# A four-layer graph network in one program: spreading two groups of loads, and splitting weights between turned units

## The chip, the core and the metric

The kernel runs on one core of a Trainium2 chip. The core has five engines: TensorE (PE) multiplies matrices, VectorE (DVE), ScalarE (ACT) and GpSimd (POOL) work on tiles in SBUF and PSUM, SyncE (SP) issues transfers; each runs its own list of instructions and waits on semaphores. The metric is the device time of one execution in microseconds. The kernel before took 2573.33 us (median of 3 runs, 2572.87 to 2573.92).

## The reference

1250 nodes with 1024 features each, 20,000 edges. Four residual layers, each on h = relu(layernorm(x)):

```python
h = jnp.maximum(_layernorm(x), 0.0)
x = x + h @ W.T + bias                      # W: edge weights scattered to (dst, src)   -> x1
h = jnp.maximum(_layernorm(x), 0.0)         # two SAGE layers on the mean of the neighbours
g = relu(h @ W_self0 + mean(h) @ W_neigh0 + b0)
x = x + g @ W_self1 + mean(g) @ W_neigh1 + b1                                    # -> x2
h = jnp.maximum(_layernorm(x), 0.0)         # GCN
x = x + relu(norm_adjacency @ (h @ W) + b)                                       # -> x3
h = jnp.maximum(_layernorm(x), 0.0)         # relational layer and a gate
u = h @ root + bias + sum(mean_r(h) @ weight[r] for r in range(8))
z = concatenate([u, h]) @ w_gate + b_gate
x = x + tanh(u) * z + h * (1.0 - z)
```

## The kernel before, in words

**Tiles and blocks.** The nodes lie in 10 tiles of up to 128 rows (the last has 98). Every 1024 x 1024 weight is used in two halves of 512 columns; such a half is a block of the list BLOCKS: the edge weights, self0, neigh0, self1, neigh1, gcn (two halves each), 16 relation blocks (REL is the first group of these), root (ROOT), gate_x (GATE_X) and gate_u (GATE_U). A group is one block times one node tile: 8 k tiles, and for each k three products, since fp32 operands are held as a high and a low part (hT_hi, hT_lo for the turned activations; wide for the weights): hi x hi, hi x lo, lo x hi. A group has four parts of two k tiles. In most blocks the first two groups are interleaved, so that k tiles 0 to 3 serve both before tiles 4 to 7 are needed; in gate_u they are not.

**Weights.** SyncE loads a k tile into raw (load_wide), ScalarE writes its high part (split_wide_hi, line 969), VectorE the low one (split_wide_lo, line 1564). There are 12 slots. Tiles 0 to 3 of a block are loaded and split one block ahead; tiles 4 to 7 are loaded while the last group of the block before gives up its slots, and split at the start of their own block. weight_prep(place) says which tiles are split in which part of which group.

**Turned units.** At the start of a layer TensorE transposes the activations, by 128 features and by a chunk of 4, 3 and 3 node tiles: a unit (turn). ScalarE copies the unit to hT_hi (turn_hi, line 961), VectorE writes the rest to hT_lo (turn_lo, line 1555). There are three banks for units, so that a fourth is turned once the first has been taken. TURN_AT puts the 8 units of chunk 0 in the first group: four in part 0, two in part 1, two in part 2.

**Sums over neighbours** (sums, sum_counts). For one destination tile d, TensorE multiplies counts, a matrix of edge counts, with the node results: two halves of 20 products. The counts lie in two tables in DRAM (atab), which GpSimd fills by scatters. For each d SyncE loads 640 KB into counts_raw and 640 KB into land, and VectorE adds them (line 1622). The counts_raw load of d waits for the sums of d - 2 (line 694), the land load for the addition of d - 1 (line 699). In the sums behind neigh0 (a = 0) SyncE also loads the first halves of x1 into y_raw (load_x1, line 707), which self1's results are added to.

**acc** holds the ten node tiles of the running sum. In the relations it is filled with the last layer's bias b3, each tile by a load of 512 KB that repeats one row (line 798); the relations' edge sums are first added to it 83 groups behind REL (add_edges, which waits for acc_init).

**gate_u.** The units of u are turned in, while for each group a second chain runs: SyncE loads x3 and a gate_x result into rings of 4, ScalarE makes relu and tanh (gate_terms), GpSimd adds three times, VectorE finishes the tile (final), SyncE stores it and reloads the ring. Between these SyncE loads k tiles 4 to 7 of gate_u's second half.

The order of every engine's work is written out in loops over groups and parts; nothing reorders it.

Of the kernel before, what the change touches and what calls it, by code (L numbers as in the profile page):

```python
# [17 lines left out]
TILES = -(-NODES // P)  # L18
# [89 lines left out]
PARTS = 4  # L108
# [92 lines left out]
def weight_prep(place):  # L201

    group, part = divmod(place, PARTS)
    q, n = divmod(group, TILES)
    if 2 <= n < 6 and part == 2 and q + 1 < len(BLOCKS):
        return [KF * (q + 1) + n - 2]
    if n == 0 and 2 < q < len(BLOCKS) and group not in SUMS_AT:
        return [KF * q + k for k in (([], [4], [5, 6], [7]) if q in PAIRED else ([4], [5, 6], [7], []))[part]]
    return []
# [18 lines left out]
ADD_COUNTS_AT = [(8, 9), (5, 8), (5, 8)]  # L228
LAST_ROWS = EDGE_COLS - P

FILL = 4

LAST_FILL, TURN_FILL = 14, 6


def weights_at(group):
    return [j for part in range(PARTS) for j in weight_prep(PARTS * group + part)]


def staged(group):
# [4 lines left out]
def build(nc, x, src, dst, etype, eweight, b0, self0, neigh0, b10, self1, neigh1, b11, gcn, b2, rel,  # L247
# [19 lines left out]
    def all_rows(bias, width=P):  # L267
        return bias.rearrange("(o f) -> o f", o=1).to_broadcast((width, FEATURES))

    ctx = ExitStack()  # L270
    with ctx:
# [266 lines left out]
        acc_init = sem("acc_init")  # L538
# [95 lines left out]
        def _(sp):  # L634
# [80 lines left out]
            def sums(a):  # L715
                if a == 2:
                    sp.wait_ge(y0_lo, TILES * 3)
                    for n in range(REST_SLOTS):
                        load_x2(n)
                for d in range(2, TILES + 2):  # L720
                    if d < TILES:
                        load_counts(a, d)
                    if a == 0 and d == 3:
                        sp.wait_ge(y0_lo, TILES)
                        for n in range(TILES):
                            sp.wait_ge(*stored_by(0, n))
                            load_x1(n, 0)
                    if a == 1:
                        store_tile(1, x2, d - 2, acc_done, ACC_NO["sum", 1, 2 * (d - 2) + 1])
                    if a == 2:  # L730
                        store_tile(2, x3, d - 2, tail_done, d - 1)
                        if d + 2 < TILES:
                            load_x2(d + 2)
                if a == 0:
                    sp.wait_ge(counts_ready, TILES)
                    sp.dma_start(land_rows[:, :], all_rows(b11)).then_inc(b11_in, 16)
# [23 lines left out]
            for group in range(EDGE_GROUPS, GATE_U + 1):  # L760
                q, n = divmod(group, TILES)
                name, _, half = BLOCKS[q]
                if group in SUMS_AT:
                    sums(SUMS_AT[group])
                if n == 0 and group > EDGE_GROUPS:
                    for k in range(4):
                        load_wide(KF * (q + 1) + k)
                if group == TO_STORED:
                    sp.wait_ge(edges_placed, 1)
                    sp.dma_start(to_tab, to_i[0:1, :]).then_inc(to_stored, 16)  # L770
                if group == INV_STORED:
                    sp.wait_ge(inv_ready, 1)
                    inv_rows = inv_tab.rearrange("(p c) o -> p (c o)", p=P + 1)
                    sp.dma_start(inv_rows[0:1, :], rel_inv[0:1, :]).then_inc(inv_stored, 16)
                    sp.dma_start(inv_rows[1:P + 1, :], rel_inv[:, :]).then_inc(inv_stored, 16)
                if LAYER_AT[2] < group <= LAYER_AT[2] + TILES:
                    sp.wait_ge(acc_done, ACC_NO["group", group - 1])
                    load_x1((group - 1) % TILES, 1)
                if name in Y_OF and half and n in COUNTS_AT[Y_OF[name]]:
                    load_counts(Y_OF[name], COUNTS_AT[Y_OF[name]].index(n))  # L780
                if name == "gcn" and half and n == 3:
                    sp.wait_ge(y0_lo, TILES * 2 + 2)
                    sp.dma_start(bias_rows[:, :], all_rows(b2)).then_inc(bias_in, 16)
                if group == REL:
                    sp.wait_ge(tail_done, TILES)
                    for i in range(TABLES):
                        sp.wait_ge(added["a"][i], landed(i, QUADS))
                    sp.wait_ge(edges_put, 16 * USED_COLS)
                    sp.dma_start(code_r[:, :], edge_tab[0:P * EDGE_TILES].rearrange("(p c) o -> p (c o)", p=P)).then_inc(code_in, 16)
                    sp.dma_start(to_r[:, :], to_tab).then_inc(code_in, 16)  # L790
                    sp.dma_start(tile_to[:, :], to_tab.to_broadcast((P, PAIRS))).then_inc(code_in, 16)
                if n == TILES - 1 and q >= 2:
                    for k in range(4, KF):
                        load_wide(KF * (q + 1) + k)
                if group == REL + 6:
                    sp.wait_ge(turned, 5 * UNITS)
                    for i in range(TILES):
                        sp.dma_start(acc[:, i, :], all_rows(b3)).then_inc(acc_init, 16)
                if group > REL and not ROOT < group <= GATE_X:
                    store_stage(group - 1)  # L800

# [106 lines left out]
        def _(act):  # L908
# [49 lines left out]
            def turn_hi(t, c, f):  # L958
                unit = UNITS * t + KF * c + f
                act.wait_ge(turned, unit + 1)  # L960
                nc.scalar.activation(hT_hi[:, f, START[c]:START[c] + WIDTH[c]], turn_bank[unit % 3][:, 0:WIDTH[c]],  # L961
                                     ACT.Copy).then_inc(turned_hi, 1)

            def split_wide_hi(j):
                if j < EDGE_TABLE_TILES:
                    act.wait_ge(raw_summed, j + 1)
                else:
                    act.wait_ge(raw_in[slot(j)], 16 * slot_uses(j))
                nc.scalar.activation(wide_of(j, 0), raw_of(j), ACT.Copy).then_inc(wide_hi, 1)  # L969
# [131 lines left out]
                    split_msg_hi(i)  # L1101

            for i in range(2 * TILES):
                for j in weights_at(GATE_U + i):
                    split_wide_hi(j)
                for p in range(PARTS * (GATE_U + i), PARTS * (GATE_U + i + 1)):
                    for t, c, f in TURN_AT.get(p, ()):
                        turn_hi(t, c, f)
                gate_terms(i)


# [225 lines left out]
        def _(dve):  # L1337
# [504 lines left out]
                    split_wide_lo(j)  # L1842

            for i in range(2 * TILES):
                for j in weights_at(GATE_U + i):
                    split_wide_lo(j)
                for p in range(PARTS * (GATE_U + i), PARTS * (GATE_U + i + 1)):
                    for t, c, f in TURN_AT.get(p, ()):
                        turn_lo(t, c, f)
                if i:  # L1850
                    final(i - 1)
            final(2 * TILES - 1)
# [23 lines left out]
```

## Time and profile before

| | |
|---|---|
| median of 3 runs | 2573.33 us (2572.87 to 2573.92) |
| profiled execution | 2575.24 us, span 2573.5 us, mean granted clock 0.992 |
| TensorE busy | 2502.0 us, 97% of the span |
| VectorE, ScalarE, GpSimd busy | 48%, 33%, 52% |
| chain that ended last | PE 86%, POOL 7%, issue 3%, DVE 2%, DMA 2% |
| transfers | 331.77 MB, mean 129 GB/s |

The profile shows one execution; its own time is 1.9 us above the median. Times in rows are us from the start of the span. A product of 512 columns starts every 0.23 us at the full clock; its row is longer, since products overlap. Line numbers are those of the kernel before.

### The profile page before, as it was taken

Reading aid. Unit: us, or ns where it says so; the run is one execution under the profiler, and the core shown is the slowest. Engines: PE = TensorE matmul, PEld = TensorE weight load, DVE = VectorE, ACT = ScalarE, POOL = GpSimd, SP = SyncE. Lnnn points to the kernel's source line nnn. Section 1 sums busy time; section 2 is a strip of 40 time slices with the busy share of each in tenths; the row PEclk is TensorE's granted clock in tenths of the full one; section 3 lists DMA queues with packets and bytes.
Section 4 is the critical chain, followed back from the end, with each engine's and each line's share of the span. In section 5 each row is a group of like instructions: output and inputs, shape, how many; then the busy total and the mean of one; then the engine's idle time right before and its main releaser. Section 6 shows DMA issues by size and latency. Waiting matters only on the chain.

```text
span 2573.5 us, 32332 instructions
## 1 busy us (share of the span) xinstructions
PE 2502.0 (97%) x11778; PEld 1981.4 (77%) x11778; DVE 1229.0 (48%) x2254; ACT 861.9 (33%) x1724; POOL 1350.3 (52%) x1078
## 2 busy tenths in 40 slices
PE   7779999999999999999999999999999999999999
PEld 3348687887888878888788888888888887888877
DVE  7785867233341452374010100345444455777676
ACT  4551320211212123213121111333333335788742
POOL 6888888888777200000777400344344444666467
PEclk9889999999999999999999999999999999999999
DMA  6654532455322351372432222455555555667644
GB/s 217 174 124 58 130 33 34 65 128 128 53 54 64 105 177 47 114 247 83 143 110 85 81 77 81 151 165 164 163 163 164 166 161 160 192 205 225 174 151 138
DMA packets 186527, 331.77 MB, mean 129 GB/s; under 512 B 73080, under 2 KB 73960, under 8 KB 186374
## 3 DMA queue, kind: packets, MB, share of 16 engines
q1 hardware_dynamic: 102038, 236.92, 27.6%
q0 software_dynamic: 84160, 92.80, 18.2%
q8 instruction: 91, 1.49, 0.3%
q14 instruction: 62, 0.51, 0.1%
q10 hardware_dynamic: 176, 0.06, 0.0%
HBM read 241.10 MB, written 88.56 MB: 128 GB/s over the span
## 4 chain that ended last, share of the span: by engine, by line
PE 86%; POOL 7%; issue 3%; DVE 2%; DMA 2%; ACT 0%; SPq 0%; DVEq 0%; POOLq 0%
PE bank L1115 86%; POOL wtab L856 7%; DMA raw<-in_L_gnn_weight 0%; DVE acc L1610 0%; DMA wtab<-wsum,idx 0%; DMA land<-atab 0%; DVE partial L1538 0%; DVE wide L1564 0%; DVE hT_lo L1555 0%; DMA ytab<-stage 0%; DMA msg<-ytab,row_r 0%; ACT hT_hi L961 0%; DMA raw<-wtab 0%; DVE same L1437 0%; ACT wide L969 0%
## 5 line engine op out<-in xcount | busy, mean ns | idle before, releaser
L1115 PE MATMUL bank<-wide,hT_hi 128*128 128x512 f32 (+1 forms) x5440 | 1696.9, 393 | 11.0 <-DVE wide L1564 8.7
L1115 PEld LDWEIGHTS bank<-wide,hT_hi 128*128 128x128 f32 (+1 forms) x5440 | 999.0, 186 | 243.1 <-issue 6.0
L1115 PE MATMUL bank<-wide,hT_lo 128*128 128x512 f32 (+1 forms) x2720 | 1063.2, 391 | 0.0
L891 POOL DMA_INDIRECT msg<-ytab,row_r x352 | 390.4, 1109 | 587.7 <-DVE split L1715 338.3
L1115 PEld LDWEIGHTS bank<-wide,hT_lo 128*128 128x128 f32 (+1 forms) x2720 | 504.4, 185 | 117.7
L1564 DVE TENSOR_TENSOR wide<-raw,wide 128x512 fp32r<-128x512 f32 x272 | 186.5, 705 | 495.8 <-ACT wide L969 495.4
L981 ACT ACTIVATE stage<-bank 128x512 f32<-128x512 f32 (+1 forms) x180 | 107.4, 597 | 664.8 <-PE bank L1115 656.2
L856 POOL DMA_INDIRECT atab<-cnt_a,idx x157 | 267.8, 1706 | 47.9 <-issue 46.9
L1715 DVE SCALAR_TENSOR_TENSOR split<-msg,inv_r,split 128x512 fp32r<-128x512 f32 x352 | 261.4, 749 | 41.6 <-ACT one_hot L1033 33.0
L1698 DVE TENSOR_TENSOR acc<-bank,acc 128x512 f32 x176 | 121.6, 691 | 292.3 <-PE bank L1115 290.2
L856 POOL DMA_INDIRECT wtab<-wsum,idx x132 | 217.1, 1645 | 54.2 <-issue 39.0
L969 ACT ACTIVATE wide<-raw 128x512 fp32r<-128x512 f32 x272 | 163.8, 623 | 232.2 <-DMA raw<-in_L_gnn_W_neigh 101.2
L880 POOL DMA_INDIRECT inv_r<-inv_tab,inv_at x176 | 173.5, 986 | 95.8 <-issue 56.2
L1115 PE MATMUL bank<-split,one_hot 128*128 128x512 f32 x704 | 217.6, 396 | 0.8 <-DVE split L1715 0.8
L870 POOL DMA_INDIRECT edge_tab<-edge_code,edge_pos x157 | 161.9, 1031 | 50.5 <-issue 50.5
L875 POOL IOTA iota_ri<- 128x128 int32 x1 | 0.2, 230 | 326.4 <-DVE acc L1644 326.4
L1115 PEld LDWEIGHTS bank<-split,one_hot 128*128 128x128 f32 x704 | 132.0, 188 | 31.1 <-DVE split L1715 1.2
L1115 PE MATMUL bank<-hT_lo,counts 128*128 128x512 f32 (+1 forms) x600 | 144.4, 395 | 3.0 <-DVE counts L1622 3.0
L1115 PE MATMUL bank<-hT_hi,counts 128*128 128x512 f32 (+1 forms) x600 | 142.7, 392 | 0.0
L1115 PEld LDWEIGHTS bank<-hT_lo,counts 128*128 128x128 f32 (+1 forms) x600 | 112.2, 187 | 30.9 <-issue 4.2
L1115 PEld LDWEIGHTS bank<-hT_hi,counts 128*128 128x128 f32 (+1 forms) x600 | 111.2, 185 | 26.5
L1555 DVE TENSOR_TENSOR hT_lo<-bank,hT_hi 128x512 fp32r<-128x512 f32 (+2 forms) x144 | 81.3, 588 | 105.2 <-ACT hT_hi L961 104.9
(202 smaller groups left out, 1861.5 us busy)
## 6 DMA issues: line engine op xcount, KB each, us to landing
ytab<-stage SPq DMA_DIRECT2D x144, 256.0 KB, 2.5
raw<-in_L_gnn_weight SPq DMA_DIRECT2D x128, 256.0 KB, 5.2
counts_raw<-atab SPq DMA_DIRECT2D x30, 640.0 KB, 4.2
land<-atab SPq DMA_DIRECT2D x30, 640.0 KB, 6.1
x<-acc SPq DMA_DIRECT2D x27, 512.0 KB, 5.4
atab<-zeros SPq DMA_DIRECT2D x20, 640.0 KB
wtab<-zeros SPq DMA_DIRECT2D x2, 4096.0 KB, 18.2
raw<-wtab SPq DMA_DIRECT2D x32, 256.0 KB, 3.9
```

The lines of the kernel that those rows point to most:

```text
L856: pool.indirect_dma_start(out=tabs[j], out_offset=bass.IndirectOffsetOnAxis(ap=idx[:, m, t:t + 1], axis=0), in_=val[:, t - first_col:t - f ...
L870: pool.indirect_dma_start(out=edge_tab, out_offset=bass.IndirectOffsetOnAxis(ap=edge_pos[:, t:t + 1], axis=0), in_=edge_code[:, t:t + 1], ...
L875: pool.iota(iota_ri[:, :], pattern=[[1, P]], base=1, channel_multiplier=0).then_inc(lanes_ready, 1)
L880: pool.indirect_dma_start(out=inv_r[:, t:t + 1], out_offset=None, in_=inv_tab, in_offset=bass.IndirectOffsetOnAxis(ap=inv_at[:, t:t + 1], ...
L891: pool.indirect_dma_start(out=msg[:, i % MSG_SLOTS, :], out_offset=None, in_=ytab[half], in_offset=bass.IndirectOffsetOnAxis(ap=row_r[:, t ...
L969: nc.scalar.activation(wide_of(j, 0), raw_of(j), ACT.Copy).then_inc(wide_hi, 1)
L981: nc.scalar.activation(stage[0:r, i % STAGE_SLOTS, :], bank[0:r, :], ACT.Copy).then_inc(evicted, 1)
L1115: return nc.tensor.matmul(o, l, r, start=start, stop=stop, **kw)
L1555: V.tensor_tensor(hT_lo[:, f, cols], turn_bank[unit % 3][:, 0:WIDTH[c]], hT_hi[:, f, cols].bitcast(FP32), ALU.subtract).then_inc(turned_lo, 1)
L1564: V.tensor_tensor(wide_of(j, 1), raw_of(j), wide_of(j, 0).bitcast(FP32), ALU.subtract).then_inc(wide_lo, 1)
L1698: V.tensor_tensor(into, banks[6 + pair % 2][:, :], into, ALU.add).then_inc(acc_step, 1)
L1715: V.scalar_tensor_tensor(out=split[:, at_slot, 1, :], in0=msg[:, i % MSG_SLOTS, :], scalar=inv_r[:, t:t + 1], in1=split[:, at_slot, 0, :]. ...
```

## The change

Three edits. In the sums behind neigh0 the ten x1 loads, so far all in step d = 3, are spread over steps 5 to 11 by the table X1_AT. The ten loads of b3, so far all at group REL + 6, go out one in each of the groups REL + 10 to REL + 19. In gate_u the splits of weight tiles follow the turned units of the same part, where so far all splits of a group stood ahead of its units.

```diff
--- before.py
+++ after.py
@@ -228,15 +228,13 @@
 ADD_COUNTS_AT = [(8, 9), (5, 8), (5, 8)]
 LAST_ROWS = EDGE_COLS - P
 
+X1_AT = {5: [0], 6: [1], 7: [2, 3], 8: [4, 5], 9: [6, 7], 10: [8], 11: [9]}
+
 
 
 FILL = 4
 
 LAST_FILL, TURN_FILL = 14, 6
-
-
-def weights_at(group):
-    return [j for part in range(PARTS) for j in weight_prep(PARTS * group + part)]
 
 
 def staged(group):
@@ -720,9 +718,10 @@
                 for d in range(2, TILES + 2):
                     if d < TILES:
                         load_counts(a, d)
-                    if a == 0 and d == 3:
+                    if a == 0 and d >= 5:
+
                         sp.wait_ge(y0_lo, TILES)
-                        for n in range(TILES):
+                        for n in X1_AT[d]:
                             sp.wait_ge(*stored_by(0, n))
                             load_x1(n, 0)
                     if a == 1:
@@ -792,10 +791,9 @@
                 if n == TILES - 1 and q >= 2:
                     for k in range(4, KF):
                         load_wide(KF * (q + 1) + k)
-                if group == REL + 6:
+                if REL + TILES <= group < REL + 2 * TILES:
                     sp.wait_ge(turned, 5 * UNITS)
-                    for i in range(TILES):
-                        sp.dma_start(acc[:, i, :], all_rows(b3)).then_inc(acc_init, 16)
+                    sp.dma_start(acc[:, n, :], all_rows(b3)).then_inc(acc_init, 16)
                 if group > REL and not ROOT < group <= GATE_X:
                     store_stage(group - 1)
 
@@ -1101,11 +1099,11 @@
                     split_msg_hi(i)
 
             for i in range(2 * TILES):
-                for j in weights_at(GATE_U + i):
-                    split_wide_hi(j)
                 for p in range(PARTS * (GATE_U + i), PARTS * (GATE_U + i + 1)):
                     for t, c, f in TURN_AT.get(p, ()):
                         turn_hi(t, c, f)
+                    for j in weight_prep(p):
+                        split_wide_hi(j)
                 gate_terms(i)
 
 
@@ -1842,11 +1840,11 @@
                     split_wide_lo(j)
 
             for i in range(2 * TILES):
-                for j in weights_at(GATE_U + i):
-                    split_wide_lo(j)
                 for p in range(PARTS * (GATE_U + i), PARTS * (GATE_U + i + 1)):
                     for t, c, f in TURN_AT.get(p, ()):
                         turn_lo(t, c, f)
+                    for j in weight_prep(p):
+                        split_wide_lo(j)
                 if i:
                     final(i - 1)
             final(2 * TILES - 1)
```

SyncE's list in the sums behind neigh0, before, at step d = 3 (y_raw<-x is x1, ISA is a wait, TENSOR_LOAD reads a count to wait for):

```order
L695 DMA counts_raw<-atab 128x1280
L660 TENSOR_LOAD quads_to
L660 ISA x2
L700 DMA land<-atab 128x1280
L707 DMA y_raw<-x 128x512 x9
L707 DMA y_raw<-x 98x512
L660 TENSOR_LOAD quads_to
L660 ISA x2
```

And after, at step d = 7:

```order
L693 DMA counts_raw<-atab 128x1280
L658 TENSOR_LOAD quads_to
L658 ISA x2
L698 DMA land<-atab 128x1280
L705 DMA y_raw<-x 128x512 x2
L658 TENSOR_LOAD quads_to
L658 ISA x2
L693 DMA counts_raw<-atab 128x1280
```

The ten x1 loads have left step 3; here two of them stand behind the land load, and behind those of steps 5 to 9 there are 1, 1, 2, 2 and 4.

SyncE's list in the relations, before, from the stores of the first groups on (ytab<-stage stores a group, raw<- loads weights, acc<-in_L_gnn_bias is b3):

```order
L741 DMA ytab<-stage 128x512 x5
L798 DMA acc<-in_L_gnn_bias 128x1024 x10
L741 DMA ytab<-stage 128x512 x3
L679 DMA raw<-in_L_gnn_weight 128x512 x4
L741 DMA ytab<-stage 128x512
L679 DMA raw<-in_L_gnn_weight 128x512 x4
```

And after:

```order
L740 DMA ytab<-stage 128x512 x8
L677 DMA raw<-in_L_gnn_weight 128x512 x4
L740 DMA ytab<-stage 128x512
L677 DMA raw<-in_L_gnn_weight 128x512 x4
L796 DMA acc<-in_L_gnn_bias 128x1024
L740 DMA ytab<-stage 98x512
L796 DMA acc<-in_L_gnn_bias 128x1024
L740 DMA ytab<-stage 128x512
```

The b3 loads stood between the fifth and the sixth store, ahead of eight weight loads; now the first stands behind those eight, and each next one between two stores.

ScalarE's list at the start of gate_u, before (stage<-bank takes the last two groups of gate_x):

```order
L981 ACTIVATE stage<-bank 128x512
L981 ACTIVATE stage<-bank 98x512
L969 ACTIVATE wide<-raw 128x512 x4
L961 ACTIVATE hT_hi<-bank 128x512 x8
L1040 ACTIVATE h_rows<-x_rows,shift,scale 128x512
L1042 ACT_TABLE_LOAD
```

And after:

```order
L979 ACTIVATE stage<-bank 128x512
L979 ACTIVATE stage<-bank 98x512
L959 ACTIVATE hT_hi<-bank 128x512 x4
L967 ACTIVATE wide<-raw 128x512
L959 ACTIVATE hT_hi<-bank 128x512 x2
L967 ACTIVATE wide<-raw 128x512 x2
L959 ACTIVATE hT_hi<-bank 128x512 x2
L967 ACTIVATE wide<-raw 128x512
L1038 ACTIVATE h_rows<-x_rows,shift,scale 128x512
L1040 ACT_TABLE_LOAD
```

Four units now stand ahead of the first split, and the other splits stand between pairs of units. VectorE's list moves in the same way: wide x4, hT_lo x8 has become hT_lo x4, wide, hT_lo x2, wide x2, hT_lo x2, wide. In the groups behind it one split moves past two or three units on both engines. TensorE's and GpSimd's lists are unchanged.

## Rows read from the trace of the kernel before

**Rows 1.** Waits of TensorE: engine, line, waited for: us in total, times, longest.

```profile
PE bank L1115 <- DVE hT_lo L1555: 7.6, 11, 3.0
```

**Rows 2.** Chain that ended last: start, us, what.

```profile
570.98 9.60 DMA land<-atab
```

**Rows 3.** Timeline of TensorE, sums behind neigh0: start, us, instructions [idle before].

```profile
560.54 4.75 PE L1115 MATMUL bank<-hT_lo,counts 128*128 128x512 f32 x20
...
570.41 4.81 PE L1115 MATMUL bank<-hT_lo,counts 128*128 128x512 f32 x20 [0.52 <-DVE counts L1622]
...
582.31 6.40 PE L1115 MATMUL bank<-hT_lo,counts 128*128 128x512 f32 x20 [2.49 <-DVE counts L1622]
...
593.14 4.75 PE L1115 MATMUL bank<-hT_lo,counts 128*128 128x512 f32 x20
...
611.52 4.75 PE L1115 MATMUL bank<-hT_lo,counts 128*128 128x512 f32 x20
```

**Rows 4.** Windows: us, busy of PE PEld DVE ACT POOL, PEclk, DMA share, GB/s.

```profile
582.30:586.00 3.70, 3.69 (x9) 2.93 (x10) 1.13 (x2) 1.58 (x2) 3.09 (x3) 0.54 0.91 263
2449.47:2453.73 4.26, 4.26 (x19) 3.58 (x19) 1.83 (x3) 0.76 (x2) 0.00 (x0) 0.60 0.77 283
```

**Rows 5.** Timeline of SyncE's queue, sums behind neigh0.

```profile
561.76 0.32 SPq L700 DMA_DIRECT2D land<-atab  x1
562.18 5.68 SPq L707 DMA_DIRECT2D y_raw<-x  x10
...
603.55 0.32 SPq L700 DMA_DIRECT2D land<-atab  x1
```

**Rows 6.** Timeline of VectorE, sums behind neigh0.

```profile
568.77 1.49 DVE L1622 TENSOR_TENSOR counts<-counts_raw,land 128x1280 fp32r<-128x1280 f32 x1 [2.69 <-DMA land<-atab]
...
609.43 1.49 DVE L1622 TENSOR_TENSOR counts<-counts_raw,land 128x1280 fp32r<-128x1280 f32 x1 [1.55 <-DMA land<-atab]
```

**Rows 7.** Waits of TensorE, 1240 to 2130 us.

```profile
PE bank L1115 <- DVE wide L1564: 1.9, 2, 1.4
```

**Rows 8.** SyncE's b3 loads; landing of line 679's loads, 1225:1245, then 1280:1310.

```profile
1215.96 7.42 SPq L798 DMA_DIRECT2D acc<-in_L_gnn_bias  x10
...
DMA to landing us min/median/max: 9.6/10.5/11.0
...
DMA to landing us min/median/max: 2.6/4.7/5.3
```

**Rows 9.** Timeline of TensorE, start of gate_u.

```profile
2444.96 1.47 PE L1115 MATMUL bank<-ident,acc 128*128 128x128 f32 x12
...
2449.47 1.00 PE L1115 MATMUL bank<-ident,acc 128*128 128x128 f32 x4 [3.03 <-DVE hT_lo L1555]
...
2458.79 0.61 PE L1115 MATMUL bank<-wide,hT_hi 128*128 128x512 f32 x2
```

**Rows 10.** Timeline of ScalarE, then of VectorE, start of gate_u.

```profile
2445.65 2.18 ACT L969 ACTIVATE wide<-raw 128x512 fp32r<-128x512 f32 x4
...
2446.31 2.50 DVE L1564 TENSOR_TENSOR wide<-raw,wide 128x512 fp32r<-128x512 f32 x4 [7.17 <-ACT wide L969]
```

**Rows 11.** Timeline of TensorE, then of VectorE, start of self1.

```profile
639.08 1.47 PE L1115 MATMUL bank<-ident,acc 128*128 128x128 f32 x12
...
641.10 0.66 PE L1115 MATMUL bank<-ident,acc 128*128 128x128 f32 x4 [0.54 <-DVE hT_lo L1555]
...
648.87 0.62 PE L1115 MATMUL bank<-wide,hT_hi 128*128 128x512 f32 x2
...
646.51 1.29 DVE L1555 TENSOR_TENSOR hT_lo<-bank,hT_hi 128x512 fp32r<-128x512 f32 x2 [0.97 <-ACT hT_hi L961]
```

**Rows 12.** Boundary of gate_u's halves: SyncE's queue, VectorE, TensorE.

```profile
2509.45 1.94 SPq L679 DMA_DIRECT2D raw<-in_L_gnn_w_gate  x4
...
2517.02 1.30 DVE L1564 TENSOR_TENSOR wide<-raw,wide 128x512 fp32r<-128x512 f32 x2 [0.73 <-ACT wide L969]
...
2517.77 0.73 PE L1115 MATMUL bank<-wide,hT_hi 128*128 128x512 f32 x2
```

## The prediction

> **What bounds the kernel now.** I read the page first: TensorE is busy for 97% of the span and carries 86% of the chain that ended last, so only time in which TensorE stands still or runs at its lower clock can be won. Then I read who TensorE waited for. The entry for hT_lo has 7.6 us in eleven waits, the longest 3.0 [rows 1]; those for counts and wide come up below in their own rows. The edits touch three places, and the chain of waits names a transfer at the first of them: a land load of 9.60 us from 570.98 [rows 2].
>
> *Place A, the sums behind neigh0.* One step d is two halves of 20 products. From 593.14 to 611.52 two steps pass, so an undisturbed step takes 9.19 us. From 560.54 to 593.14, three steps, 32.60 us pass instead of 27.57: 5.03 us too many [rows 3]. They split into 0.52 of waiting plus 0.16 of other delay before 570.41 (9.87 - 9.19 = 0.68), 2.71 up to 582.31, and 1.64 behind it, where nothing is waited for but the granted clock is 0.54, half speed, from 582.3 to 586.0 [rows 3, 4]. The stretch before had TensorE idle for 2.49 us [rows 3]. The ten x1 loads, 256 KB each, go out from 562.18 on, behind the land load of 561.76 [rows 5]; that one has landed by 568.77, after 7.0 us, when VectorE's addition can start, against 5.9 us (603.55 to 609.43) where no x1 load is under way, and the next takes 9.60 [rows 2, 5, 6].
>
> *Place B, the first boundary inside the relations.* The ten b3 loads (512 KB each) go out in 7.42 us from 1215.96, and the eight weight loads of 1225 to 1245 then land after 9.6 to 11.0 us. At the next boundary, without them, the same loads land after 2.6 to 5.3 us [rows 8]. TensorE waits 1.9 us for wide in two pieces, and these are its only waits for wide between 1240 and 2130 [rows 7].
>
> *Place C, the start of gate_u.* TensorE turns three units of u from 2444.96, then stands still for 3.03 us until 2449.47 [rows 9]: ScalarE splits four weight tiles (2.18 us from 2445.65) before it copies the first turned unit, and VectorE does the same (2.50 us from 2446.31) [rows 10]. From 2449.47 to 2453.73 the clock is 0.60 [rows 4]. Group 0 of gate_u with its eight turned units ends at 2458.79, 13.83 us after the turning began [rows 9].
>
> **The change part by part.** No instruction is added or taken away, and the order on TensorE and on GpSimd is the same; on SyncE loads move, on ScalarE and VectorE splits.
>
> *A.* With no x1 load until step 5, the land loads of steps 3 and 4 have only their counts load beside them. The stalls at 570.41 and 582.31 go and the half-speed stretch with them: 5.03 us. What may come instead: steps 5 to 9 now have 1, 1, 2, 2 and 4 x1 loads right behind their land load (the loads of d = 10 and 11 wait for nothing, so they follow step 9's). The room there: the addition of step 7 starts at 609.43, takes 1.49, ends at 610.92, and TensorE takes it up at 611.52 [rows 3, 6]: 0.60 us. Ten loads behind a land load cost it 7.0 - 5.9 = 1.1 us [rows 5, 6]; so one to four of them cost between nothing and 1.1, the first 0.6 of it unseen, and three steps lose between 0 and 3 x (1.1 - 0.6) = 1.5 us. I take 0.4, near the low end, since 0.5 MB is a fifth of what the burst put there. A comes to 4.6 us (3.5 to 5.0). In the Trainium skill, "DMA: Bandwidth & Descriptors", section "Queues, rings and completion order", descriptors of one queue are consumed in ring order, so that a load issued later would take nothing from one issued before; the row of 561.76 against that of 603.55 speaks for a little loss all the same, though one pair of landings is thin evidence. By that rule A would be 5.0 and the whole sum 0.4 larger. The x1 tiles are wanted only once the first self1 group is done, at 648.87 [rows 11]; the last of them goes out about a step after 611.52, near 621, so 28 us earlier. If that cover failed, ScalarE and VectorE would take self1 late and TensorE would wait for a bank.
>
> *B.* The b3 loads now follow one by one, each group adding 512 KB beside one 256 KB store. The weight loads of the first boundary have the channel to themselves, as at the second [rows 8], and 1.9 us go [rows 7]. At the second boundary the tenth b3 load goes out right behind k tiles 4 to 7. Landings of 9.6 to 11.0 us cost TensorE 1.9 us in all, so the room reaches to some 9 us; 5.3 us plus 1.1, what a far larger burst cost a load ahead of it in A, stays inside. The tiles of acc are first added to 83 groups behind REL, the loads go out by group 19, and a group of 24 products takes 24 / 20 x 9.19 / 2 = 5.5 us: some 350 us of room. Bounds 1.4 to 1.9; I take 1.9, the row itself.
>
> *C.* The nearest row is the start of self1, where the same eight units are turned with no split between: from 639.08 to 648.87, 9.79 us for what takes 13.83 here [rows 9, 11]. Of the 4.04 us between them, 2.5 are the shorter wait (3.03 against 0.54 [rows 9, 11]) and 1.5 the clock. The four splits now stand between the units. Split 4 fits into idle time on both engines. Splits 5 and 6 take VectorE 1.25 us (2.50 / 4 each [rows 10]) where it had 0.97 us of idle time ahead of the last two units [rows 11]: these ended 646.51 + 1.29 - 639.08 = 8.72 us after the start and now slip by 0.28 to 9.00; split 7, 0.63 long, ends at about 9.65 with its release. TensorE wants k tile 7 three products of 0.23 ahead of the end, at 9.79 - 0.68 = 9.11: a new wait of 0.54 us. C gains 4.04 - 0.54 = 3.5 us (2.5, if the clock falls all the same, to 4.0). In the groups behind, one split moves past two or three turned units; those are wanted groups later, so nothing.
>
> The sum: 4.6 + 1.9 + 3.5 = 10.0 us. The profiled execution took 2575.24 us (span 2573.5), so it would take 2565.2. It lies 1.9 above the median of the runs, 2573.33; taken from that, the forecast is **2563.3 us**. Worst to best terms give 7.4 to 10.9 us.
>
> **The rivals.**
> *Gate given back (15%).* In gate_u's second half the weight tiles 4 to 7 stand on SyncE behind loads that wait for VectorE's results. They go out at 2509.45, VectorE splits the last two from 2517.02, and TensorE takes the third at 2517.77, just as the first of the two is done [rows 12]. If TensorE runs ahead and the chain of GpSimd, VectorE and SyncE does not, it waits here for all that it has won in C: 2563.3 + 3.5 = 2566.8, or 2568.3 with another 1.5 at half speed. For it: the rows show no slack at this place. Against it: each of GpSimd's first rounds begins with ScalarE's tanh, behind the turned units, which TensorE paces; then all moves together.
>
> *Small collisions in A (8%).* All three crowded steps lose their 0.5: 1.1 more than taken, 2564.4, a little more if the clock falls in one of them.
>
> *x1 was not the cause (4%).* Land was slowed by GpSimd's scatters, and A brings nothing: 2567.9. Against it: the scatters run on beside step 7, whose land load took 5.9.
>
> *Slower (3%).* The x1 pairs and the four of step 9 slow the next land load as the burst did: each of steps 7, 8, 9 pays 2.71 + 1.64 = 4.35 us, 13.1 in all. With 5.0, 1.9 and 3.5 gained that is +2.7: 2576.0. It decides from 3.5 us lost in a step, that is a land load near 9.5 us. Against it: 1.8 MB in 9.19 us is 195 GB/s; the burst had 3.8 MB.
>
> **How the numbers follow.** The forecast has 70%, the rivals 30%. Its own range is 2562 to 2565.5; with the first rivals taken in, 2561.5 to 2568.0. A difference of 0.2% (5.1 us) is about what a measurement of this kernel tells from none. Faster than 2568.2: the forecast, the collisions, and most of the other two, 92%; no change 5%; slower 3%.
>
> **What would show it.** A: steps from 560.54 on of 9.2 us each, land loads of 5 to 6.5 us in steps 3 and 4, clock 1.00 throughout; wrong, if TensorE waits for counts in steps 7 to 9. B: no wait for wide near 1240, weight loads landing in about 5 us. C: a wait near 0.5 us for hT_lo and perhaps one near 0.5 for wide at k tile 7, the group ending 10.3 us after its turning began, clock 1.00; wrong, if a wait for wide shows up at the start of gate_u's second half. The forecast as a whole is wrong if TensorE's idle and half-speed time shrinks by 10 us and the span doesn't, or if the first stall is merely moved.

## The result: 7.2 us faster, and the profile after

The changed kernel takes **2566.0 us** (median of 16 runs, 2563.6 to 2569.7), beside 2573.35 us of the kernel before (16 runs, 2569.4 to 2576.6). The ratio is 0.9972, with a 95% interval of 0.9966 to 0.9978: 7.2 us less (5.7 to 8.7). The forecast was 2563.3 us and a range of 2561.5 to 2568.0. The profiled execution took 2566.23 us with a span of 2564.5: 9.0 us under the span of the first profile, of which I had forecast 10.0.

The page of the changed kernel, the busy times and the chain by engine:

```profile
PE 2496.7 (97%) x11764; PEld 1978.2 (77%) x11778; DVE 1225.7 (48%) x2254; ACT 862.5 (34%) x1724; POOL 1346.1 (52%) x1078
...
PE 85%; POOL 7%; issue 2%; DVE 2%; DMA 2%; ACT 0%; SPq 0%; DVEq 0%; POOLq 0%
```

TensorE's share of the span is what it was, since only small stalls went.

**Place A.** TensorE's timeline after (start, us, instructions):

```profile
560.36 4.75 PE L1113 MATMUL bank<-hT_lo,counts 128*128 128x512 f32 x20
...
569.55 4.75 PE L1113 MATMUL bank<-hT_lo,counts 128*128 128x512 f32 x20
...
578.74 4.76 PE L1113 MATMUL bank<-hT_lo,counts 128*128 128x512 f32 x20
...
587.92 4.75 PE L1113 MATMUL bank<-hT_lo,counts 128*128 128x512 f32 x20
...
615.48 4.75 PE L1113 MATMUL bank<-hT_lo,counts 128*128 128x512 f32 x20
```

Every step takes 9.19 us and none has a wait, where [rows 3] had 0.52 and 2.49. SyncE's queue and VectorE's additions of the same stretch, and last the addition of step 4 in the kernel before:

```profile
570.77 0.32 SPq L698 DMA_DIRECT2D land<-atab  x1
...
598.33 0.32 SPq L698 DMA_DIRECT2D land<-atab  x1
598.74 0.86 SPq L705 DMA_DIRECT2D y_raw<-x  x2
...
576.85 1.49 DVE L1620 TENSOR_TENSOR counts<-counts_raw,land 128x1280 fp32r<-128x1280 f32 x1 [1.75 <-DMA land<-atab]
...
604.15 1.49 DVE L1620 TENSOR_TENSOR counts<-counts_raw,land 128x1280 fp32r<-128x1280 f32 x1 [1.50 <-DMA land<-atab]
...
580.67 1.49 DVE L1622 TENSOR_TENSOR counts<-counts_raw,land 128x1280 fp32r<-128x1280 f32 x1 [4.66 <-DMA land<-atab]
```

From the issue of a land load to its addition: 6.08 us for step 4 (9.69 before, from 570.98 [rows 2] to 580.67), and 5.82 us for step 7, with two x1 loads right behind it.

**Place B.** The entry of [rows 7] is gone: between 1240 and 2130 us TensorE waits for nothing. The b3 loads stand one to a group, and the weight loads of the first boundary land as fast as [rows 8] had it for the second; those of the second, with the tenth b3 load behind them, became slower, without a wait: up to 8.0 us, where I had allowed for 5.3 + 1.1 = 6.4. SyncE's first and last b3 load, then the landings of the weight loads of the first and of the second boundary:

```profile
1232.03 0.48 SPq L796 DMA_DIRECT2D acc<-in_L_gnn_bias  x1
...
1283.78 0.43 SPq L796 DMA_DIRECT2D acc<-in_L_gnn_bias  x1
...
DMA to landing us min/median/max: 2.8/4.9/5.4
...
DMA to landing us min/median/max: 2.8/6.8/8.0
```

**Place C.** TensorE's timeline at the start of gate_u:

```profile
2439.02 1.47 PE L1113 MATMUL bank<-ident,acc 128*128 128x128 f32 x12
2441.08 0.66 PE L1113 MATMUL bank<-ident,acc 128*128 128x128 f32 x4 [0.59 <-DVE hT_lo L1553]
...
2447.48 0.62 PE L1113 MATMUL bank<-wide,hT_hi 128*128 128x512 f32 x2
...
2448.66 0.70 PE L1113 MATMUL bank<-wide,hT_hi 128*128 128x512 f32 x2 [0.32 <-DVE wide L1562]
...
2449.43 0.62 PE L1113 MATMUL bank<-wide,hT_hi 128*128 128x512 f32 x2
```

The wait of 3.03 us [rows 9] is 0.59 long. The new wait stands at k tile 7. Its row says 0.32 us, but the tile's first product starts 1.18 us after that of k tile 6, where three products take 0.69; so the delay is 0.49 us, near the 0.54 that was forecast. The second group's first product comes 2449.43 - 2439.02 = 10.4 us after the turning began (13.83 before), where 10.3 was forecast. The windows of the two stretches of [rows 4] (PEclk is the number behind the counts) have the full clock:

```profile
582.30:586.00 3.70, 3.70 (x18) 3.02 (x17) 0.75 (x1) 0.00 (x0) 3.09 (x2) 1.00 0.85 235
2441.08:2445.00 3.92, 3.92 (x24) 3.41 (x25) 3.20 (x6) 2.72 (x6) 0.00 (x0) 1.00 0.95 343
```

**What is new.** TensorE waits for VectorE's counts in the two later sums, where the first profile had no such wait, and 0.17 us for wide at the start of gate_u's second half. First the waits of 880 to 1180 us, then that for wide of 2436 to 2560 us, the one at k tile 7 included (total, times, longest), then the row at the half's boundary:

```profile
PE bank L1113 <- DVE counts L1624: 0.6, 1, 0.6
PE bank L1113 <- DVE counts L1620: 0.5, 1, 0.5
...
PE bank L1113 <- DVE wide L1562: 0.5, 2, 0.3
...
2508.06 0.73 PE L1113 MATMUL bank<-wide,hT_hi 128*128 128x512 f32 x2 [0.17 <-DVE wide L1562]
```

**The 9.0 us by stretches.** I measured four stretches between marks on TensorE: A from step 0's first product of the sums behind neigh0 to self1's first turned unit; S the two later sums, from first product to the next turning; B from REL's turning to gate_u's; C from there to the last product of gate_u's first half. Sum of the changes: A 96.90 to 91.86, S 183.90 to 185.65, B 1274.66 to 1272.19, C 68.43 to 65.04, that is -5.04 + 1.75 - 2.47 - 3.39 = -9.15; the rest of the program gives +0.15.

### The profile page after: what moved, and what is told of

It is laid out like the page before. It is cut to its first block, busy times and chain, and to the rows that moved or that the text cites. A ratio compares the mean times of both kernels' runs of the same rounds, so it can differ in the third digit from the quotient of the medians.

```text
span 2564.5 us, 32324 instructions
## 1 busy us (share of the span) xinstructions
PE 2496.7 (97%) x11764; PEld 1978.2 (77%) x11778; DVE 1225.7 (48%) x2254; ACT 862.5 (34%) x1724; POOL 1346.1 (52%) x1078
## 4 chain that ended last, share of the span: by engine, by line
PE 85%; POOL 7%; issue 2%; DVE 2%; DMA 2%; ACT 0%; SPq 0%; DVEq 0%; POOLq 0%
PE bank L1113 85%; POOL wtab L854 7%; DMA wtab<-wsum,idx 1%; DMA land<-atab 1%; DVE acc L1608 0%; DVE partial L1536 0%; DVE hT_lo L1553 0%; DMA raw<-in_L_gnn_w_gate 0%; DVE wide L1562 0%; DMA ytab<-stage 0%; ACT hT_hi L959 0%; DMA msg<-ytab,row_r 0%; DVE counts L1620 0%; DMA raw<-wtab 0%; DVE same L1435 0%
```

## The experiments

The theory: three causes, each worth what its own stretch loses, and added up. The rival: the first profile is one draw. Its stalls hang on how transfers happen to meet, and what one execution lost is not what the median loses. All times stand in us; the table is worked out from the timelines, one profiled execution each (S is the sum of both later sums):

```
kernel                        A       S       B        C      span
before                        96.90  183.90  1274.66  68.43  2573.5
before again                  94.78  185.62  1273.05  68.44  2571.3
before + filling              98.70  184.72  1272.82  66.89  2573.2
before + filling, again       98.11  185.68  1272.24  66.89  2572.7
b3 alone                      93.32  185.30  1272.03  68.43  2567.8
gate_u's splits alone         95.54  185.74  1273.30  65.05  2570.0
x1 alone                      93.14  185.22  1273.74  66.89  2567.0
after                         91.86  185.65  1272.19  65.04  2564.5
after again                   92.97  184.61  1271.12  65.05  2563.7
after, x1 all late            91.97  186.15  1272.40  65.03  2564.2
  + even splits               92.07  185.62  1270.82  64.46  2562.5
  + even splits, again        92.05  185.63  1270.84  64.46  2562.4
after, x1 in two bursts       92.82  186.52  1271.00  65.01  2565.0
```

### x1 alone

```diff
+X1_AT = {5: [0], 6: [1], 7: [2, 3], 8: [4, 5], 9: [6, 7], 10: [8], 11: [9]}
...
-                    if a == 0 and d == 3:
+                    if a == 0 and d >= 5:
                         sp.wait_ge(y0_lo, TILES)
-                        for n in range(TILES):
+                        for n in X1_AT[d]:
```

> Only the x1 loads are spread; b3 and the gate as before. Theory T1 (each place costs in every execution what its profile showed): 5.0 us faster than before, and the profile shows ten steps of 9.19 us behind neigh0. Rival T2 (the stalls are drawn anew in each execution, and the profiled one of before had large ones; its time was 1.9 us above the median): 3 to 4 us faster. Sites B and C should again show a wait for wide near 1235 (1.9 us in the first profile) and one of 3.0 us for hT_lo at the start of gate_u with the clock at half speed behind it; by T2 they differ from those numbers by half a microsecond or more.

Measured: 2569.66 us (11 runs) beside 2574.04 (24 runs), ratio 0.9981 (0.9972 to 0.9990): 4.9 us less (2.6 to 7.2). (Here and below, "less" is worked out from the ratio; the medians themselves lie 4.4 us apart.) That interval holds both T1's 5.0 and T2's 3 to 4, so the time decides nothing; the profile does, as A loses 1.3 us where T1 had ten steps of 9.19. The stall at step 4 is gone, but a smaller one came: TensorE's timeline and the chain of waits at step 7, whose land load has two x1 loads right behind it:

```profile
605.98 4.81 PE L1117 MATMUL bank<-hT_lo,counts 128*128 128x512 f32 x20 [0.62 <-DVE counts L1624]
...
597.22 6.67 DMA land<-atab
```

That load needed 7.12 us to its addition, against 5.82 in the changed kernel's first profile. So the burst was the cause of the large stall. A smaller one comes in some executions: it costs this profile's A 1.3 us, where I had priced a step at 0 to 0.5.

The same profile has a surprise at the start of gate_u, which this kernel leaves as before. Timeline of TensorE, then the window behind the wait:

```profile
2444.70 0.66 PE L1117 MATMUL bank<-ident,acc 128*128 128x128 f32 x4 [3.03 <-DVE hT_lo L1557]
...
2444.70:2448.96 4.26, 4.26 (x26) 3.65 (x27) 2.95 (x5) 1.69 (x3) 0.00 (x0) 1.00 0.68 259
```

The same wait of 3.03 us as in [rows 9], but the granted clock stays at 1.00 where [rows 4] had 0.60, and C is 1.54 us shorter. Near 1238 TensorE waits 1.0 us for wide, where [rows 7] had 1.9. Both speak for T2.

### b3 alone

```diff
-                if group == REL + 6:
+                if REL + TILES <= group < REL + 2 * TILES:
                     sp.wait_ge(turned, 5 * UNITS)
-                    for i in range(TILES):
-                        sp.dma_start(acc[:, i, :], all_rows(b3)).then_inc(acc_init, 16)
+                    sp.dma_start(acc[:, n, :], all_rows(b3)).then_inc(acc_init, 16)
```

> Only the b3 loads are spread; x1 and the gate as before. T1: 1.9 us faster. T2: 0.5 to 1.5 us faster. Site A should show the stalls of before (5.03 us over three steps) by T1, another sum by T2.

Measured: 2571.65 us (11 runs), ratio 0.9988 (0.9979 to 0.9997): 3.1 us less (0.8 to 5.4), above both forecasts, with an interval that doesn't tell them apart. There is no wait for wide in the relations, and B is 1272.03. The burst of x1 loads is still in this kernel, and yet its profile lost only 1.4 us in A, as T2 had it ("another sum"). TensorE's timeline at step 4, then at gate_u's start, and the window behind that:

```profile
579.36 4.79 PE L1114 MATMUL bank<-hT_lo,counts 128*128 128x512 f32 x20 [1.25 <-DVE counts L1621]
...
2443.67 1.03 PE L1114 MATMUL bank<-ident,acc 128*128 128x128 f32 x4 [3.03 <-DVE hT_lo L1554]
...
2443.67:2447.93 4.26, 4.26 (x18) 3.58 (x19) 1.83 (x3) 0.75 (x2) 0.00 (x0) 0.60 0.78 277
```

The wait behind the same ten loads is 1.25 us here, where [rows 3] had 2.49, and the granted clock behind it is 1.00.

### gate_u's splits alone

```diff
             for i in range(2 * TILES):
-                for j in weights_at(GATE_U + i):
-                    split_wide_hi(j)
                 for p in range(PARTS * (GATE_U + i), PARTS * (GATE_U + i + 1)):
                     for t, c, f in TURN_AT.get(p, ()):
                         turn_hi(t, c, f)
+                    for j in weight_prep(p):
+                        split_wide_hi(j)
```

(and the same for VectorE's low parts)

> Only the splits of gate_u's weights stand between the turned units. T1: 3.5 us faster, less 0.3 for a wait at the start of gate_u's second half. T2: 2.5 to 3, since the 1.5 us at half speed need not come in every execution.

Measured: 2568.80 us (8 runs), ratio 0.9977 (0.9966 to 0.9987): 5.9 us less (3.3 to 8.8). That is more than either theory had (3.2, and 2.5 to 3), and both lie outside the interval, T1's just so; the profile, with 3.4 us less in C, doesn't say where the rest came from. C falls to 65.05, and A, left as before, shows a third size of stall: 1.75 us, with step 4's first half at 6.45 in place of 4.75 us. At the start of gate_u's second half it waits 0.53 us, where 0.3 was expected. Step 4:

```profile
581.10 6.45 PE L1115 MATMUL bank<-hT_lo,counts 128*128 128x512 f32 x20 [1.75 <-DVE counts L1622]
```

### All three, once more

The same source as the changed kernel, timed beside the three parts.

> The changed kernel once more, for its size beside the three parts on one chip and for a second profile. T1: 9 to 10 us faster, T2: 7.3 us faster, as in the first timing, and the sum of the three parts within 1 us of it. The waits for counts in the sums behind neigh1 and gcn (0.5 and 0.6 us in the first profile) stand at other steps or are missing, if they are chance landings.

Measured: 2565.43 us (5 runs), ratio 0.9962 (0.9949 to 0.9976): 9.8 us less (6.2 to 13.1). The three parts by themselves add up to 4.9 + 3.1 + 5.9 = 13.9, with intervals that allow 6.7 to 21.4. The sum lies 4.1 us off, where it was expected within 1 us; with such intervals nothing follows for or against adding up, and T1 and T2 both lie inside this kernel's own. The waits for counts in the later sums were 0.5 us behind neigh1 and 0.6 behind gcn in the first profile; here the first is missing and the second stands where it stood, 0.50 us long. In place A this second profile has a wait at step 7, where the first had none:

```profile
608.05 4.12 PE L1113 MATMUL bank<-hT_lo,counts 128*128 128x512 f32 x17 [0.59 <-DVE counts L1620]
```

### Is it the clock: filling the wait

Into the kernel before, ahead of gate_u's fourth turned unit, go eleven products whose result nobody reads.

```diff
+                    if (t, c, f) == (5, 0, 3):
+                        pe.wait_ge(wide_lo, split_no(KF * (group // TILES)))
+                        for _ in range(11):
+                            mm(banks[7][:, :], ident[:, :], wide_of(KF * (group // TILES), 0), True, True)
```

> The kernel before, with 11 products of 512 columns into a free bank ahead of the fourth turned unit of u, where TensorE otherwise stands still for 3.0 us. The wait stays, only TensorE's clock is acted on. Theory (the half-speed stretch behind the wait comes in some executions and not in others: it did in two of three profiles with this wait, costing 1.5 us): always clock 1.00 here, group 0 of gate_u ends 12.3 us after its turning began, median 0.5 to 1.5 us faster. Rival (the clock is not what lengthens the products there): no gain, products still 0.43 us apart.

Measured: 2575.61 us (11 runs) beside 2573.65 (19 runs), ratio 1.0009 (1.0000 to 1.0018): no gain, where 0.5 to 1.5 us were expected. A second timing, with this expectation:

> The kernel before with 11 filling products ahead of gate_u's fourth turned unit, timed a second time. If the filling only keeps the clock (theory), gate_u's stretch is 66.9 us in the profile and the ratio to the kernel before lies at 1.0 or down to 0.9994 (1.5 us in two of three executions is 1.0 us, 0.0004). Rival: the products cost time of their own somewhere that the profile's stretches don't show, and the ratio is again 1.0009 with an interval above 1.0.

It gave 2573.62 us (11 runs) beside 2573.71 (15 runs), ratio 0.9999 (0.9990 to 1.0008), as the theory has it; the cost of the first timing did not come again. TensorE's timeline in the first of the two:

```profile
2446.93 2.77 PE L1115 MATMUL bank<-wide,ident 128*128 128x512 f32 x11
2450.20 0.66 PE L1115 MATMUL bank<-ident,acc 128*128 128x128 f32 x4 [0.50 <-DVE hT_lo L1559]
```

In both profiles C is 66.89, exactly 1.54 us under 68.43: the unit is turned no sooner (4.50 us behind the first, as before), and what goes is the half-speed stretch. The 3.39 us of C are thus 1.85 us of order and 1.54 us of clock. "x1 alone" shows the same 66.89 with nothing filled in, so two profiles don't prove that the products kept the clock. The medians show no gain. Both profiles lost more in A than any other (6.8 and 6.2 us), so that their spans hide it. Row and window of TensorE at step 4 in the second one:

```profile
582.13 7.70 PE L1115 MATMUL bank<-hT_lo,counts 128*128 128x512 f32 x20 [3.00 <-DVE counts L1626]
...
582.13:585.83 3.70, 3.70 (x9) 2.93 (x10) 1.12 (x2) 1.58 (x2) 3.09 (x3) 0.50 0.75 207
```

Whether that is chance, or whether the longer program shifts something on the way, stays open. Nothing in it changed ahead of gate_u.

### The kernel before, once more

> The kernel before once more, for one more sample of its own stretches. Theory (the stall in the sums behind neigh0, and the half-speed stretch behind gate_u's turning, are drawn anew in each execution): this profile's stretch of step 0 to self1 lies anywhere between 93 and 99 us rather than at the 96.90 of the first profile, the relations at 1272.8 to 1274.7 us, and gate_u's stretch at one of two values, 68.4 (half speed behind the 3.0 us wait) or 66.9 us. Rival (each place costs a fixed time): 96.9, 1274.7 and 68.4 us again, to 0.3 us each.

One execution of 2573.11 us, span 2571.3, 2.2 under the first profile with nothing changed. A is 94.78, B 1273.05, and C again 68.44: the first two lie within the theory's ranges and away from the rival's fixed values, and C took the dear one of its two. Its wait for wide in B is 0.8 us, where [rows 7] had 1.9. That entry (1240 to 2130 us), then TensorE's timeline at step 4 and the window behind it, then the window at gate_u:

```profile
PE bank L1115 <- DVE wide L1564: 0.8, 1, 0.8
...
581.85 4.81 PE L1115 MATMUL bank<-hT_lo,counts 128*128 128x512 f32 x20 [2.70 <-DVE counts L1622]
...
581.85:585.55 3.70, 3.70 (x16) 3.08 (x17) 1.11 (x2) 1.58 (x2) 3.09 (x3) 1.00 0.83 231
...
2447.49:2451.75 4.26, 4.26 (x18) 3.60 (x19) 1.83 (x3) 0.75 (x2) 0.00 (x0) 0.60 0.75 254
```

A wait of 2.70 us, longer than the 2.49 of [rows 3], and no half speed behind it. The half speed alone, 1.6 us, is most of the 2.1 us by which A differs between two executions of one kernel.

### Are the x1 loads still in the way: all behind the last addition

```diff
-                    if a == 0 and d >= 5:
-
-                        sp.wait_ge(y0_lo, TILES)
-                        for n in X1_AT[d]:
-                            sp.wait_ge(*stored_by(0, n))
-                            load_x1(n, 0)
...
+                    sp.wait_ge(y0_lo, TILES)
+                    for n in range(TILES):
+                        sp.wait_ge(*stored_by(0, n))
+                        load_x1(n, 0)
```

The added lines stand once, behind the loop over d and its last wait.

> The changed kernel with all ten x1 loads behind the last land load has landed (after the wait for the last addition), so that none stands behind a land load. Theory (two x1 loads behind step 7's land load delay it past its room of 0.6 us, which the profiles of two of three kernels with the spread loads show as a wait of 0.6): ten steps of 9.19 us, no wait for counts behind neigh0, 0.5 to 1 us faster than the changed kernel, so 8 to 10 faster than before. Rival (those waits are chance landings, whatever stands behind): waits of about 0.6 us again at some step. A second rival: x1 comes too late for self1 at 643 and TensorE waits there for a bank.

Measured: 2565.35 us (6 runs), ratio 0.9967 (0.9955 to 0.9979). A is 91.97, and the waits of TensorE from 550 to 640 us hold only the turning:

```profile
PE bank L1111 <- DVE hT_lo L1551: 0.5, 1, 0.5
```

No wait for counts here, nor in the two profiles of the kernel with even splits below, which has x1 in the same place. From 640 to 860 us TensorE waits for nothing, so x1 does not come too late for self1. The 8.5 us less (5.4 to 11.6) lie in the theory's 8 to 10, but the 0.5 to 1 us over the changed kernel can't be seen against its ratios, 0.9972 and 0.9962.

### Two bursts of five

```diff
-X1_AT = {5: [0], 6: [1], 7: [2, 3], 8: [4, 5], 9: [6, 7], 10: [8], 11: [9]}
+X1_AT = {3: range(0, 5), 6: range(5, 10)}
...
-                    if a == 0 and d >= 5:
+                    if a == 0 and d in X1_AT:
```

> The changed kernel with the x1 loads in two bursts of five, behind the land loads of steps 3 and 6. Theory (what delays the next land load is the bytes of the burst still to be moved when it goes out, and beside it one's own land load by sharing): each burst costs the next step's land load about half of what ten cost, landing after 7 to 8 us, a wait of 0 to 1 us in steps 4 and 7, no half speed. Rival (any load behind a land load costs its full time at once): the land loads of steps 3 and 6 themselves land after 7 us or more and TensorE waits in these steps.

One execution, 2566.78 us. A is 92.82; there are two small waits for counts, 0.16 us at step 4, whose land load stands behind the first burst, and 0.36 us at step 6, whose load stands ahead of the second. TensorE's waits from 550 to 640 us:

```profile
PE bank L1113 <- DVE counts L1620: 0.5, 2, 0.4
```

So five loads at once nearly fit in this one execution: from issue to addition the load behind the first five needed 6.65 us and the one behind the second five 5.62, where the one behind ten needed 7.7 to 9.8. The theory had 7 to 8 us for both and so missed. The rival missed at step 3 (6.07 us, no wait) and came near at step 6, whose own load needed 6.85 us.

### What is left in gate_u

On top of the late x1 loads, tiles 4 and 5 are split in part 0 of gate_u's first group, 6 and 7 in part 1, and SyncE issues the second half's last weights ahead of the ring loads of its round.

```diff
+    if n == 0 and q == GATE_U // TILES:
+        return [KF * q + k for k in ([4, 5], [6, 7], [], [])[part]]
...
+                if j == TILES + 1:
+                    for k in range(4, KF):
+                        load_wide(KF * (len(BLOCKS) - 1) + k)
```

(The last three lines stood behind the ring loads and now stand ahead of them; the edit of the late x1 loads is as above.)

> As the run before, and at gate_u's start tiles 4 and 5 are split behind the first four turned units, 6 and 7 behind the next two; and the loads of the last weight tiles 4 to 7 go out ahead of the ring loads of that step. Theory: the waits for wide of 0.3 us at gate_u's k tile 7 and of 0.2 to 0.5 at its second half are both gone, 0.5 us faster than the run before, 9 to 10.5 faster than before. Rival: splitting two tiles in a row delays the next turned units, and a wait for hT_lo of 0.3 to 0.6 takes their place.

Measured: 2565.12 us (8 runs), ratio 0.9969 (0.9959 to 0.9980): 8.0 us less (5.1 to 10.6), where 9 to 10.5 were expected. And a second time:

> All x1 loads behind the wait for the last addition, gate_u's first tiles split evenly over k tiles 4 to 7, and the second half's last weights ahead of the ring loads, timed a second time beside the kernel before. Its profile had no wait left at k tile 7 and at the second half, 0.6 us under the changed kernel's stretch. Theory (the profile's stretches add up): 0.5 to 1.5 us less than the changed kernel, ratio 0.9958 to 0.9966. Rival (not to be told from the changed kernel): 0.9966 to 0.9972.

2564.19 us (5 runs), ratio 0.9966 (0.9952 to 0.9980). TensorE's waits of 2436 to 2560 us in the second:

```profile
PE bank L1113 <- DVE hT_lo L1553: 0.6, 1, 0.6
```

Both waits for wide are gone, the wait for hT_lo is the 0.59 us of the changed kernel, C is 64.46 in both profiles, and their spans are the shortest of all. Of the 0.6 us in C and the small waits of A, the timing tells nothing: the ratio lies on the edge between theory and rival, inside the changed kernel's interval. It beats the kernel before, and is not shown to beat the changed one.

## Why the prediction came out as it did

**Where.** Time was won at all three places, and the first profile has the signs that I had named: steps of 9.19 us, no wait for wide in the relations, a group end at 10.4 us, full clock. A sign against me, a wait for counts in steps 7 to 9, is missing there and stands in the second profile (0.59 us, step 7). The sign against me in C, a wait for wide at the start of gate_u's second half, did show, though only 0.17 us long. Each part alone is faster, with an interval that leaves 1.0 out.

**Place A, mis-sized.** I took 5.03 us as what the burst costs. Six profiles with the burst lose 5.0, 2.9, 1.4, 3.7, 6.8 and 6.2 us against ten undisturbed steps (91.88), 4.35 in the mean. What they share is the load behind the burst: from issue to addition 9.69, 9.17, 7.72, 8.33, 9.76 and 9.63 us, against 6.08 to 6.48 in the six profiles with no x1 load ahead of it. Half speed behind the wait, 1.64 us of my 5.03, came in four of the six.

**The collisions, mis-sized as well.** I took 0.4 us and gave "small collisions" 8%, with 1.5 us lost. The three profiles with the spread loads lost 0.0, 1.1 and 1.3 us, mean 0.8; two of three came near the rival's case. Whether the x1 loads make these is not settled: step 7's load needed 7.12 and 7.31 us in the two and 5.82 in the third, and 5.11 to 6.44 in nine profiles with no x1 load behind it, but it also needed 7.92 us in the first filled kernel, with no x1 load about (a wait of 1.43 us). So A is worth 4.35 - 0.8 = 3.6 us in the mean, where I had 4.6. Without the two filled kernels, which lost most, it would be 3.25 - 0.8 = 2.5. Of the price for a load *ahead* of the burst, 1.1 us, the six profiles leave less: 7.01, 6.25, 4.72, 6.37, 6.54 and 6.44 us against 5.47 to 5.73 in six others, 0.7 in the mean. In the Trainium skill, "DMA: Bandwidth & Descriptors", section "Queues, rings and completion order", the descriptors (the pieces of a transfer) are consumed in ring order on each of the transfer engines, though a later one may finish its write before an earlier one. The trace agrees with the order in the main: the load behind the ten loses 9.05 - 6.34 = 2.7 us in the mean, the one ahead of them 0.7. That it would lose nothing was my step from the rule, and the 0.7 speaks against it.

**Place B, right in the mean of the stretch, high for the wait it was read from.** 1.9 forecast; means 1273.30 (six with the burst) and 1271.49 (seven without): 1.8. But the waits for wide at this boundary were 1.9, 0.8, 0.9, 0.5, 1.4 and 1.0 us in the six, 1.1 in the mean, and none in the seven. So the row that I took whole was the dearest of six, and the agreement of 1.8 with 1.9 is partly luck: the stretches overlap (1272.24 to 1274.66 and 1270.82 to 1272.40), and other waits in them differ too. At the second boundary I priced the tenth b3 load at 1.1 us; the weight loads landed up to 2.7 us later than before (8.0 against 5.3), inside the room.

**Place C, right in the first profile, too large for the median.** 3.5 forecast, 3.39 seen, with a delay of 0.49 at k tile 7 where I had 0.54. But the half speed, 1.54 of it, came in three of the four profiles with the unfilled 3.03 us wait. Mean 68.05 - 65.04 = 3.0.

**The rivals.** Gate given back did not happen: 0.17 us at the boundary where the rival wanted 3.5, and 0 to 0.53 us in the four other profiles with splits in this order (the filled kernel, in the old order, waits there too, 0.36 and 0.17). That x1 was not the cause is ruled out by "x1 alone", and "slower" by every timing.

**What made the forecast 2.7 us too low** are two steps, either of which accounts for more than half of it (1.6 and 1.9 us). The terms read from one execution were too large for the mean: A 4.6 for 3.6 and C 3.5 for 3.0. And I took their sum from the *median* of the runs, though that execution lay 1.9 us above it. Its A, B and C lay 0.7, 1.4 and 0.4 us above the means of the profiles with the same loads and splits, so an execution above the median had dear stalls at all three places. Taken from the execution's own time, as the sum was made, 2575.2 - 10.0 = 2565.2 us, 0.8 under what was measured. The mean terms, 3.6 + 1.8 + 3.0 = 8.4 us, lie inside both intervals of the change (5.7 to 8.7 and 6.2 to 13.1), as do 7.7 us without the two filled kernels (2.5 + 2.2 + 3.0). They are means of three to seven single profiles that differ by microseconds, so they show the direction and not the tenth. The first profile was odd in a second place too: S was 183.90 there and 184.6 to 186.5 in the twelve others, changed or not. So the change is not needed for the waits for counts at 917.83 and 1148.40; "before again" has them too (0.50 and 0.69).

## What to carry to other kernels

A burst of large loads that nobody needs soon can cost the first transfer behind it (here 2.7 us in the mean), not the stage it serves; spread it, or put it behind the last wanted load, and look at how the next load lands. Before a sum from one profile is taken off a median, ask on which side of the median that execution lay, and count stalls that hang on meetings of transfers at a mean, not at the value seen. Where an engine copies for TensorE's first units, let it do that before any work whose result is wanted later.

## What the runs showed of the hardware

One wait may or may not be followed by half speed. Half speed is the lower of the clock's two levels, 1.2 of 2.4 GHz; a number between 0.50 and 1.00 is the mean of a stretch with both. Behind 3.03 us of standing still at gate_u the granted clock was 0.60 in three executions and 1.00 in one; in A it was 1.00 behind 2.70 us, 0.50 behind 3.00, 0.54 behind 2.49 and behind 3.10, 0.62 behind 1.75, and 1.00 behind 1.25. With eleven products of 512 columns in the gap, leaving 0.50 us of it, the clock was full in both profiles, as it was once without them. The wait behind the burst varied from 1.25 to 3.10 us between executions with the same loads, and the single executions of the kernel before spread over 2569.2 to 2580.0 us, more than the change is worth.
